# A four-layer graph network on one NeuronCore: the first layer in four passes over k, each k tile of its scattered weights loaded when the quads of edges it needs have landed

## The chip, the core and the metric

The kernel runs on one core of a Trainium2 chip. The metric is the device time of one execution in microseconds (us). TensorE (PE) has a clock with two levels, 1.2 and 2.4 GHz; the profile gives the granted clock as a share of the higher one. VectorE is DVE, ScalarE is ACT, GpSimd is POOL, and SP is the sync engine, which here only issues DMAs.

## What is computed

Four residual layers over 1250 nodes with 1024 features, and 20000 edges that are sorted by `dst`. The first layer builds a dense 1024 x 1024 matrix out of the edges by scatter-add and multiplies by it. The second and third gather neighbours, the fourth does so for eight edge types and ends in a gate.

```
edge_index = stack([src, dst])
h = relu(layernorm(x));  W = zeros(1024, 1024).at[src, dst].add(edge_weight)   # out-of-range pairs drop
x = x + h @ W.T + bias                                       # layer 0: "edge"
h = relu(layernorm(x));  mean0 = segment_sum(h[src], dst) * deg_inv
h = relu(h @ W_self0 + mean0 @ W_neigh0 + b0)                # layer 1a: "self0", "neigh0"
x = x + h @ W_self1 + mean(h) @ W_neigh1 + b1                # layer 1b
x = x + relu(gcn(relu(layernorm(x))));  x = x + gated_rgcn(relu(layernorm(x)))
```

Rows of the scattered table in DRAM are `dst` (the k of the product), columns are `src`. With sorted edges, the edges of one k tile (128 values of `dst`) are consecutive.

## The kernel before

**Tiling.** Nodes are ten tiles of up to 128 rows, features eight k tiles of 128 and two halves of 512 columns. A *group* is one node tile times one half: eight k tiles, each three matmuls of 128 x 512 (high part by high, high by low, low by high, which gives fp32 accuracy with fp32r operands), 24 in all, into one PSUM bank. Groups 0 to 19 are the first layer (half 0 for all ten tiles, then half 1), 20 to 39 self0, 40 to 59 neigh0; then come the 20 sums over neighbours of that layer (`sum_counts`), and so on. Work around a group is put by *places*, four to a group (`PARTS`).

**Edges.** All 20000 edges lie as 125 partitions x 160 columns, and four columns are a *quad*. A loop of 40 turns finds edges with the same (src, dst) in a quad: ACT writes four diagonals (`spread`), PE spreads them over the partitions (`cast`), ACT copies the row out (`copy_row`), DVE compares (`mark`), PE adds equal ones up (`sum_equal`), DVE writes index and value (`take_sums`). POOL then scatters each column with one indirect accumulate DMA: 160 columns of the weights into `wtab`, 160 of ones into `atab` (the adjacency counts by 128 x 1280 rows of destinations), 160 of packed edge codes into `edge_tab`. Quads alternate between two copies of each table, and a quad waits until the one two before it has landed (`sems[q % TABLES]`), since two accumulating DMAs on one address may not overlap. The two copies are added on chip (`sum_raw`).

**Ahead of the first layer.** SP zeroes the tables and loads x; DVE takes the moments of layer 0 behind the loop of quads, then places the edges by node tile (`place_edges`) and compares for the degrees (`make_hot`, 20 batches, each eight small matmuls of PE in `count_batch`); PE turns h (`turn`), ACT and DVE write its high and low parts (`turn_hi`, `turn_lo`). SP loads the first k tiles only when all 160 columns of `wtab` have landed (both waits on `added["w"]`). Each is added, cast to high (`split_wide_hi`, ACT) and its low part taken (`split_wide_lo`, DVE). PE then runs groups 0 and 1 k by k and the rest group by group. `TURN_AT` puts the turns of the next layer between groups: for layer 1 the first chunk of nodes (tiles 0 to 3) lies in group 16, the second (4 to 6) in group 19, the third in group 22.

**Ahead of the neighbour sums.** `load_counts` reads a tile of `atab` when all 160 of its columns have landed, for tiles 0 and 1 in neigh0's half 1, and then one tile ahead in each step of the sums.

## Time and profile before

| | us |
|---|---|
| median of 3 runs | 2790.46 |
| lowest, highest | 2783.07, 2794.8 |
| the profiled execution, its time | 2784.68 |
| its span from first to last instruction | 2782.9 |
| busy in the span: PE, DVE, ACT, POOL | 2523.2, 1241.8, 782.5, 1454.4 |

The profiled execution lies 5.8 us below the median. The page cuts the span into 40 slices of 69.6 us: a digit is the busy share in tenths. The chain of waits goes back from the last instruction to what released it each time; PE holds 82% of it, POOL's scatter into `wtab` 6%. Rows of a timeline give start, duration, engine, line and operation, and in brackets the idle time before it and what ended that. A row with "x4" merges four instructions.

### The profile page before, as it was taken

What the parts mean: (1) busy time and instruction counts of PE and PEld (TensorE: products, weight loads), DVE (VectorE), ACT (ScalarE), POOL (GpSimd) and SP (SyncE); (2) the same over time, 40 slices, a digit from 0 to 9 for tenths busy, and PEclk for the clock granted to TensorE, in tenths of its full rate; (3) what the DMA queues carried; (4) which work ended last, traced back from release to release, by engine and by line L of the source; (5) the groups of instructions that cost most, each with busy time, mean ns of one, the idle gap of its engine ahead of it and who ended that gap; (6) DMA issues with size and microseconds to landing.
All of it is one profiled execution on the core that took longest, in us unless ns stands there. A gap on an engine that the chain in (4) does not pass through costs nothing.

```text
span 2782.9 us, 32265 instructions
## 1 busy us (share of the span) xinstructions
PE 2523.2 (91%) x11586; PEld 1991.8 (72%) x11586; DVE 1241.8 (45%) x2563; ACT 782.5 (28%) x1372; POOL 1454.4 (52%) x1087
## 2 busy tenths in 40 slices
PE   6824069999999999999999999999999999999898
PEld 2313058888788887787878888877888788777576
DVE  7898035312333135336401101144444446877775
ACT  4422013202121121321312111233333333445442
POOL 4788888888888800000077720134344434666666
PEclk7555579999999999999999999999999999999899
DMA  9644565334643326137243223345555555566733
GB/s 298 99 1 1 0 130 107 44 31 69 147 91 57 31 86 198 41 110 241 103 138 102 78 76 105 111 153 162 158 163 158 161 159 150 170 189 204 198 124 121
DMA packets 204744, 331.48 MB, mean 119 GB/s; under 512 B 91500, under 2 KB 92256, under 8 KB 204606
## 3 DMA queue, kind: packets, MB, share of 16 engines
q1 hardware_dynamic: 101566, 236.97, 25.4%
q0 software_dynamic: 103040, 92.68, 21.4%
q8 instruction: 85, 1.39, 0.2%
q14 instruction: 53, 0.43, 0.1%
HBM read 241.10 MB, written 88.44 MB: 118 GB/s over the span
## 4 chain that ended last, share of the span: by engine, by line
PE 82%; POOL 6%; DMA 4%; DVE 4%; issue 3%; ACT 1%; DVEq 0%; SPq 0%; ACTq 0%; POOLq 0%
PE bank L883 82%; POOL wtab L662 6%; DMA wtab<-wsum,idx_w 2%; DMA land<-atab 1%; DVE split L1356 1%; DMA raw<-in_L_gnn_weight 1%; DVE wide L1228 1%; DVE same L1101 1%; DVE acc L1340 1%; DVE counts L1265 0%; DVE before L1105 0%; DMA raw<-wtab 0%; POOL acc L702 0%; POOL x_rows L703 0%; DVE one_hot L1354 0%
## 5 line engine op out<-in xcount | busy, mean ns | idle before, releaser
L883 PE MATMUL bank<-wide,hT_hi 128*128 128x512 f32 (+1 forms) x5360 | 1672.5, 393 | 119.3 <-DVE wide L1228 119.2
L883 PEld LDWEIGHTS bank<-wide,hT_hi 128*128 128x128 f32 (+1 forms) x5360 | 987.6, 186 | 351.4 <-issue 106.3
L883 PE MATMUL bank<-wide,hT_lo 128*128 128x512 f32 (+1 forms) x2680 | 1047.9, 391 | 0.0
L690 POOL DMA_INDIRECT msg<-ytab,row_r x352 | 407.4, 1157 | 614.3 <-DVE split L1356 372.2
L883 PEld LDWEIGHTS bank<-wide,hT_lo 128*128 128x128 f32 (+1 forms) x2680 | 497.8, 186 | 116.0
L1228 DVE TENSOR_TENSOR wide<-raw,wide 128x512 fp32r<-128x512 f32 x268 | 183.6, 703 | 522.3 <-ACT wide L758 522.1
L662 POOL DMA_INDIRECT wtab<-wsum,idx_w x160 | 259.9, 1625 | 93.1 <-issue 44.4
L770 ACT ACTIVATE stage<-bank 128x512 f32<-128x512 f32 (+1 forms) x180 | 107.6, 598 | 673.9 <-PE bank L883 666.5
L813 ACT ACTIVATE split<-msg,inv_r 128x512 fp32r<-128x512 f32 x352 | 247.5, 719 | 165.7 <-PE bank L883 146.6
L669 POOL DMA_INDIRECT edge_tab<-edge_code,edge_pos x160 | 258.8, 1618 | 54.1 <-issue 54.1
L662 POOL DMA_INDIRECT atab<-cnt_a,idx_a x160 | 256.3, 1602 | 48.8 <-issue 48.1
L1356 DVE SCALAR_TENSOR_TENSOR split<-msg,inv_r,split 128x512 fp32r<-128x512 f32 x352 | 262.2, 745 | 10.5 <-ACT split L813 10.5
L1340 DVE TENSOR_TENSOR acc<-bank,acc 128x512 f32 x176 | 121.7, 691 | 322.6 <-PE bank L883 321.7
L758 ACT ACTIVATE wide<-raw 128x512 fp32r<-128x512 f32 x268 | 162.0, 623 | 295.1 <-DVE raw L1224 130.3
L883 PE MATMUL bank<-split,one_hot 128*128 128x512 f32 x704 | 231.7, 414 | 13.2 <-DVE split L1356 13.2
L679 POOL DMA_INDIRECT inv_r<-inv_tab,inv_at x176 | 173.5, 986 | 96.1 <-issue 56.7
L674 POOL IOTA iota_ri<- 128x128 int32 x1 | 0.2, 234 | 371.4 <-DVE acc L1287 371.4
L883 PEld LDWEIGHTS bank<-split,one_hot 128*128 128x128 f32 x704 | 134.6, 195 | 53.3 <-DVE split L1356 20.2
L883 PE MATMUL bank<-hT_lo,counts 128*128 128x512 f32 (+1 forms) x600 | 142.9, 392 | 4.1 <-DVE counts L1265 2.8
L883 PE MATMUL bank<-hT_hi,counts 128*128 128x512 f32 (+1 forms) x600 | 142.7, 392 | 0.0
L1219 DVE TENSOR_TENSOR hT_lo<-bank,hT_hi 128x512 fp32r<-128x512 f32 (+2 forms) x144 | 82.2, 589 | 117.2 <-ACT hT_hi L750 116.4
L883 PEld LDWEIGHTS bank<-hT_lo,counts 128*128 128x128 f32 (+1 forms) x600 | 110.9, 185 | 31.9 <-issue 5.7
(185 smaller groups left out, 1660.3 us busy)
## 6 DMA issues: line engine op xcount, KB each, us to landing
ytab<-stage SPq DMA_DIRECT2D x144, 256.0 KB, 2.6
raw<-in_L_gnn_weight SPq DMA_DIRECT2D x128, 256.0 KB, 5.2
counts_raw<-atab SPq DMA_DIRECT2D x30, 640.0 KB, 4.3
land<-atab SPq DMA_DIRECT2D x30, 640.0 KB, 6.0
x<-acc SPq DMA_DIRECT2D x27, 512.0 KB, 5.1
atab<-zeros SPq DMA_DIRECT2D x2, 6400.0 KB, 54.4
wtab<-zeros SPq DMA_DIRECT2D x2, 4096.0 KB, 23.2
raw<-in_L_gnn_W_self SPq DMA_DIRECT2D x32, 256.0 KB, 4.6
```

Of the source, the lines that this page charges most:

```text
L662: pool.indirect_dma_start(out=tabs[q % TABLES], out_offset=bass.IndirectOffsetOnAxis(ap=idx[:, t:t + 1], axis=0), in_=val[:, t:t + 1], in_ ...
L669: pool.indirect_dma_start(out=edge_tab, out_offset=bass.IndirectOffsetOnAxis(ap=edge_pos[:, t:t + 1], axis=0), in_=edge_code[:, t:t + 1], ...
L679: pool.indirect_dma_start(out=inv_r[:, t:t + 1], out_offset=None, in_=inv_tab, in_offset=bass.IndirectOffsetOnAxis(ap=inv_at[:, t:t + 1], ...
L690: pool.indirect_dma_start(out=msg[:, i % MSG_SLOTS, :], out_offset=None, in_=ytab[half], in_offset=bass.IndirectOffsetOnAxis(ap=row_r[:, t ...
L758: nc.scalar.activation(wide_of(j, 0), raw_of(j), ACT.Copy).then_inc(wide_hi, 1)
L770: nc.scalar.activation(stage[0:r, i % STAGE_SLOTS, :], bank[0:r, :], ACT.Copy).then_inc(evicted, 1)
L813: nc.scalar.activation(split[:, i % SPLIT_SLOTS, 0, :], msg[:, i % MSG_SLOTS, :], ACT.Copy, scale=inv_r[:, t:t + 1]).then_inc(split_hi, 1)
L883: return nc.tensor.matmul(o, l, r, start=start, stop=stop, **kw)
L1219: V.tensor_tensor(hT_lo[:, f, cols], turn_bank[unit % 3][:, 0:WIDTH[c]], hT_hi[:, f, cols].bitcast(FP32), ALU.subtract).then_inc(turned_lo, 1)
L1228: V.tensor_tensor(wide_of(j, 1), raw_of(j), wide_of(j, 0).bitcast(FP32), ALU.subtract).then_inc(wide_lo, 1)
L1340: V.tensor_tensor(into, banks[6 + pair % 2][:, :], into, ALU.add).then_inc(acc_step, 1)
L1356: V.scalar_tensor_tensor(out=split[:, at_slot, 1, :], in0=msg[:, i % MSG_SLOTS, :], scalar=inv_r[:, t:t + 1], in1=split[:, at_slot, 0, :]. ...
```

## The change

The edges lie in another way: column t holds edges 128t to 128t + 127 (157 columns are used of 160). They come in as rows by 12 DMAs (four on SP, eight on ACT) and PE transposes them. A quad now holds 512 consecutive edges, so k tile k is complete when a certain quad has landed. DVE counts that on chip (`count_quads`, behind the loop), SP reads the count (`wait_quads`), and waits for it before each k tile. POOL scatters `wtab` for quads 0 to 32 only (edges with `dst` below 1024 end there by the seed's inputs), then all of `atab`, then the last 25 columns of `wtab`. Quads 0 and 1 go to table 0, quad 2 to table 1, then they alternate.

The first layer goes over k in four passes: k tiles 0 to 3, then 4 and 5, then 6, then 7. Each pass runs all ten node tiles with both halves, and DVE adds each result to `acc` (four banks are used). Node tiles 0 and 1 go k by k in the first pass. The moments of layer 1 for tiles 0 to 3 come inside the last pass on DVE; the turns of layer 1 lie at self0's groups 0, 2 and 5. `place_edges`, `make_hot` and `count_batch` move from ahead of the first layer into self0 and neigh0. Zero fill of `atab` and the load of x are cut into 30 DMAs, two for each landed quad. Four small DVE steps of the loop are merged. `load_counts` of layer 1 moves to later groups and waits by tile. The core of the diff:

```
+PASSES = [(0, 1, 2, 3), (4, 5), (6,), (7,)]
+H1_ROWS = CHUNKS[0][1]
+PLACE_AT = {PARTS * (EDGE_GROUPS + 8) + i + (3 if i > SCAN_STEPS else 0): i for i in range(SCAN_STEPS + 7)}
+HOT_AT = {PARTS * (EDGE_GROUPS + 14) + 1 + 2 * i: i for i in range(BATCHES)}
...
-            for j in range(TABLES):
-                sp.wait_ge(added["w"][j], 16 * (1 + 2 * QUADS))
-            for j in range(SLOTS):
-                load_wide(j)
...
+            for q in range(3 * TILES // 2):
+                sp.wait_ge(added["w"][table_of(q)], landed(table_of(q), q + 1))
+                for i in (2 * q, 2 * q + 1):
+                    step, n = divmod(i, TILES)
+                    if step == 0:
+                        sp.dma_start(acc[0:ROWS[n], n, :], x[P * n:P * n + ROWS[n], :]).then_inc(x_in, 16)
+                    else:
+                        sp.dma_start(atab2[step - 1][n], zeros[:, :]).then_inc(zeroed["a"][step - 1], 16)
...
+            def wait_quads(name, n):
+                counts_then = [sp.value_load(quads_to[0:1, i, n:n + 1], min_val=16, max_val=landed(i, QUADS)) for i in range(TABLES)]
+                for i in range(TABLES):
+                    sp.wait_ge(added[name][i], counts_then[i])
...
+            sp.wait_ge(waits_ready, 1)
+            for k in range(KF - 1):
+                wait_quads("w", k)
+                load_wide(2 * k)
+                load_wide(2 * k + 1)
+            sp.wait_ge(turned, UNITS)
+            sp.dma_start(bias_rows[:, :], all_rows(b10)).then_inc(bias_in, 16)
+            for k in range(KF):
+                load_wide(EDGE_TABLE_TILES + k)
+            wait_quads("w", KF - 1)
+            load_wide(LAST_K)
+            load_wide(LAST_K + 1)
...
+            for q in range(TAIL_QUADS[0]):
+                scatter("w", q, wsum, 0)
+            for q in range(QUADS):
+                scatter("a", q, cnt_a, 0)
+            for q in TAIL_QUADS:
+                scatter("w", q, wsum_tail, TAIL_COL)
...
+            for k in range(4):
+                if k == 3:
+                    for f in range(KF):
+                        turn(0, 1, f)
+                for n in range(2):
+                    for half in range(2):
+                        edge_group(0, n, half, [k])
+            for i, ks in enumerate(PASSES):
+                for n in range(0 if i else 2, TILES):
+                    if i == 0 and n == 3:
+                        for f in range(KF):
+                            turn(0, 2, f)
+                    for half in range(2):
+                        edge_group(i, n, half, ks)
...
+            for n in range(TILES):
+                take_edge(1, n)
+            for half in range(2):
+                split_edge(2 * 6 + half)
+            for n in range(TILES):
+                take_edge(2, n)
+                if n < KF:
+                    split_wide_lo(EDGE_TABLE_TILES + n)
+            for half in range(2):
+                split_edge(LAST_K + half)
+            last = len(PASSES) - 1
+            for n in range(H1_ROWS):
+                take_edge(last, n)
+            for n in range(H1_ROWS):
+                take_moments(1, n)
+                if n:
+                    take_norm(1, n - 1)
+            take_norm(1, H1_ROWS - 1)
+            for n in range(H1_ROWS, TILES):
+                take_edge(last, n)
```

How the order moves at three places. On POOL, the scatters before (the names are table, value, index):

```order
L662 DMA wtab<-wsum,idx_w 1049088x1 x160
L662 DMA atab<-cnt_a,idx_a 1638912x1 x160
L669 DMA edge_tab<-edge_code,edge_pos 23040x1 x160
L674 IOTA iota_ri 128x128
L679 DMA inv_r<-inv_tab,inv_at 128x1 x176
```

and now:

```order
L788 DMA wtab<-wsum,idx 1049088x1 x132
L788 DMA atab<-cnt_a,idx 1638912x1 x157
L788 DMA wtab<-wsum_tail,idx 1049088x1 x25
L802 DMA edge_tab<-edge_code,edge_pos 23040x1 x157
L807 IOTA iota_ri 128x128
```

Twenty-eight columns of `wtab` no longer lie ahead of the weights' load, and `atab` starts that much earlier. On PE, what stands behind the loop of quads, before (the end of the counting of degrees and the start of the turns):

```order
L883 MATMUL bank<-hot_tile,hot_lo 128x80 [waits hot_ready]
L883 MATMUL bank<-hot_tile,hot_lo 128x80 x7
L883 MATMUL bank<-ident,h_rows 128x128 [waits h0_ready]
L883 MATMUL bank<-ident,h_rows 128x128 x11
L883 MATMUL bank<-ident,h_rows 128x128 [waits turned_lo]
```

and now (the count of quads, then the first turns):

```order
L1042 MATMUL bank<-in_tile,ones_b 128x400 [waits tiles_marked,consts]
L1042 MATMUL bank<-in_tile,ones_b 128x400 x3
L1042 MATMUL bank<-ident,h_rows 128x128 [waits h0_ready]
L1042 MATMUL bank<-ident,h_rows 128x128 x11
L1042 MATMUL bank<-ident,h_rows 128x128 [waits turned_lo]
```

The 160 small matmuls are gone from here and stand between groups of self0 and neigh0. On DVE, how the k tiles of the first layer are split, before (`raw` and `wide` are one half of a k tile, raw and split; the rows stand ahead of the whole layer, and the last two are the first results of PE):

```order
L1224 TENSOR_TENSOR raw<-raw 128x512 [waits raw_in7]
L1228 TENSOR_TENSOR wide<-raw,wide 128x512 [waits wide_hi] x2
L1254 TENSOR_TENSOR acc<-bank,acc 128x512 [waits group_done,b0_added]
L1254 TENSOR_TENSOR acc<-bank,acc 128x512 [waits group_done]
L1224 TENSOR_TENSOR raw<-raw 128x512 [waits raw_in8]
```

and now, between the third and the fourth pass:

```order
L1472 TENSOR_TENSOR wide<-raw,wide 128x512 [waits wide_hi]
L1516 TENSOR_TENSOR acc<-bank,acc 128x512 [waits edge_done,acc_done] x2
L1516 TENSOR_TENSOR acc<-bank,acc 98x512 [waits edge_done,acc_done] x2
L1468 TENSOR_TENSOR raw<-raw 128x512 [waits raw_in2]
L1472 TENSOR_TENSOR wide<-raw,wide 128x512 [waits wide_hi]
L1468 TENSOR_TENSOR raw<-raw 128x512 [waits raw_in3]
L1472 TENSOR_TENSOR wide<-raw,wide 128x512 [waits wide_hi]
```

The two halves of the last k tile are split only behind the last addition of the pass before.

## Rows read from the trace of the kernel before

**Rows 1.** The page, busy tenths in 40 slices of the span.

```profile
PE   6824069999999999999999999999999999999898
PEclk7555579999999999999999999999999999999899
```

**Rows 2.** Chain of waits in order of time: start us, us, what.

```profile
357.77 5.25 DMA wtab<-wsum,idx_w
...
364.43 5.21 DMA raw<-wtab
...
371.11 367.14 PE bank L883 x1640
```

**Rows 3.** Timeline of POOL, scatter into wtab: quads 0, 2 and 6 start.

```profile
31.94 1.67 POOL L662 DMA_INDIRECT wtab<-wsum,idx_w  x1 [25.69 <-DMA wtab<-zeros]
...
51.88 1.80 POOL L662 DMA_INDIRECT wtab<-wsum,idx_w  x1 [4.46 <-DMA wtab<-wsum,idx_w]
...
96.78 1.55 POOL L662 DMA_INDIRECT wtab<-wsum,idx_w  x1 [4.42 <-DMA wtab<-wsum,idx_w]
```

**Rows 4.** Stretches, line 662: window, length, POOL busy (count), clock, DMA share, GB/s.

```profile
104.50:359.60 255.10, 214.01 (x132) 0.53 0.48 1
359.60:665.00 305.40, 256.30 (x160) 0.97 0.45 78
```

**Rows 5.** Timeline, the loop of quads: its first steps, its last.

```profile
20.52 1.67 DVE L1101 TENSOR_SCALAR same<-key_row,key 128x512 bf16<-128x512 f32 x4 [2.50 <-ACT key_row L722]
...
22.23 0.63 DVE L1105 TENSOR_TENSOR before<-same,below 128x128 bf16<-128x128 bf16 x4
...
25.32 0.60 ACT L722 ACTIVATE key_row<-bank 128x512 f32<-128x512 f32 x1 [2.04 <-PE bank L883]
...
26.90 2.07 PE L883 MATMUL bank<-diag,ones_f 128*128 128x512 f32 x2 [0.34 <-issue]
...
162.26 0.15 DVE L1120 TENSOR_TENSOR idx_a<-idx_f,spare_a 128x4 int32<-128x4 f32 x1
```

**Rows 6.** Timeline, DVE, PE and ACT between the loop and the first layer.

```profile
162.34 1.28 DVE L1202 BATCH_NORM_STATS2 partial<-acc 128x6 f32<-128x512 f32 x2
...
179.35 1.82 DVE L1128 TENSOR_TENSOR hot_to<-iota,dst_n 128x1600 bf16<-128x1600 f32 x1
...
202.16 1.22 DVE L1174 TENSOR_TENSOR hot_lo<-iota,dst_lo 128x1024 bf16<-128x1024 f32 x1
...
206.04 0.71 PE L883 MATMUL bank<-hot_tile,hot_lo 128*128 128x80 bf16 x8 [1.09 <-DVE hot_tile L1174]
...
241.35 0.60 ACT L750 ACTIVATE hT_hi<-bank 128x512 fp32r<-128x512 f32 x1
...
247.14 3.49 ACT L732 ACTIVATE h_rows<-acc,shift,scale 128x1024 f32<-128x1024 f32 x3
```

**Rows 7.** Timeline, the first k tile split, and triples of matmuls at either clock.

```profile
368.16 0.69 DVE L1224 TENSOR_TENSOR raw<-raw 128x512 f32<-128x512 f32 x1 [90.68 <-DMA raw<-wtab]
...
368.88 0.63 ACT L758 ACTIVATE wide<-raw 128x512 fp32r<-128x512 f32 x1 [103.39 <-DVE raw L1224]
...
372.52 1.05 PE L883 MATMUL bank<-wide,hT_hi 128*128 128x512 f32 x2
...
373.80 1.05 PE L883 MATMUL bank<-wide,hT_hi 128*128 128x512 f32 x2
...
378.81 0.62 PE L883 MATMUL bank<-wide,hT_hi 128*128 128x512 f32 x2
...
379.49 0.62 PE L883 MATMUL bank<-wide,hT_hi 128*128 128x512 f32 x2
```

**Rows 8.** Timeline: a turn of three node tiles, self0's first result, the first sum over neighbours.

```profile
489.17 0.49 PE L883 MATMUL bank<-ident,acc 128*128 128x128 f32 x3
...
494.83 0.68 DVE L1254 TENSOR_TENSOR acc<-bank,bias_rows 128x512 f32<-128x512 f32 x1
...
710.51 4.75 PE L883 MATMUL bank<-hT_lo,counts 128*128 128x512 f32 x20
```

More of the change, by code:

```diff
@@ L102 @@
 ORDER, ACC_NO = [], {}
-for _g in range(GROUPS):
+for _u in range(EDGE_USES):
+    ACC_NO["edge", _u] = len(ACC_NO) + 1
+for _g in range(EDGE_GROUPS, GROUPS):
     if _g in SUMS_AT:
@@ L108, with split_no, table_of, landed @@
     ORDER.append(("group", _g))
-    if BLOCKS[_g // TILES][0] in ("edge", "self0", "self1"):
+    if BLOCKS[_g // TILES][0] in ("self0", "self1"):
         ACC_NO["group", _g] = len(ACC_NO) + 1
 BANK_AT = {use: i for i, use in enumerate(ORDER)}
+LAST_K = EDGE_TABLE_TILES - 2
+SPLIT_ORDER = list(range(LAST_K)) + list(range(EDGE_TABLE_TILES, EDGE_TABLE_TILES + KF)) + [LAST_K, LAST_K + 1]
+SPLIT_NO = {j: i + 1 for i, j in enumerate(SPLIT_ORDER)}
+def split_no(j):
+    return SPLIT_NO.get(j, j + 1)
+def table_of(quad):
+    return (quad + 1) % TABLES if quad else 0
+def landed(j, quads):
+    return 16 * (1 + sum(table_of(t // 4) == j for t in range(min(4 * quads, USED_COLS))))
+TAIL_QUADS = range(FEATURES * EDGES // NODES // (4 * P) + 1, QUADS)
+TAIL_COL = 4 * TAIL_QUADS[0]
 def weight_prep(place):
@@ L260, in build @@
[L260 to L267 removed]
+        iota = prep("iota", [P, EDGE_TILES], FP32)
@@ L429, in wide_of, with done_no, edge_bank, taken_before @@
         def wide_of(j, part):
[L430 removed]
+            return wide[:, slot(j), part, :]
+        def done_no(group):
+            return group - EDGE_GROUPS + 1
         def wide_free(j):
+            if j < EDGE_TABLE_TILES:
+                return edge_done, PASS_USES * (PASS_OF[j // 2] + 1)
             q, k = divmod(j, KF)
[L435 removed]
+            return (wide_used, (KF - 1) * (q - 2) + k + 1) if k < KF - 1 else (group_done, done_no(TILES * (q + 1) - 1))
+        def edge_bank(use):
+            return banks[3 + use % EDGE_BANKS]
         def bank_of(*use):
[L438 removed]
+            return banks[3 + BANK_AT[use] % BANKS]
+        def taken_before(at):
+            if at >= BANKS:
+                return taken(ORDER[at - BANKS])
+            return acc_done, ACC_NO["edge", max(u for u in range(EDGE_USES) if u % EDGE_BANKS == at)]
         def taken(use):
@@ new lines, in scatter @@
+            def scatter(name, q, val, first_col):
+                m, tabs = {"w": (0, wtab), "a": (1, atab)}[name]
+                j = table_of(q)
+                link = added[name][j]
+                if q in (0, 2):
+                    pool.wait_ge(zeroed[name][j], 16 if name == "w" else 16 * TILES)
+                pool.wait_ge(idx_ready, (QUADS if val is wsum_tail else q) + 3)
+                pool.wait_ge(link, landed(j, q))
+                for t in range(4 * q, min(4 * q + 4, USED_COLS)):
+                    pool.indirect_dma_start(
+                        out=tabs[j], out_offset=bass.IndirectOffsetOnAxis(ap=idx[:, m, t:t + 1], axis=0),
+                        in_=val[:, t - first_col:t - first_col + 1], in_offset=None, compute_op=ALU.add).then_inc(link, 16)
@@ L1084, in _ @@
+            for a in range(2):
                 last = V.tensor_copy(by_edge[:, :, a, 2:COLS], w_parts[:, :, :].rearrange("p c t -> p t c"))
@@ L1242, in take @@
                     return
-                if name == "edge":
-                    rest = into
-                    if group == 0:
-                        dve.wait_ge(b0_added, TILES)
                 if name == "self0":
+                    if half == 0 and n < H1_ROWS:
+                        dve.wait_ge(*stored_by(0, n))
                     rest = bias_rows[0:r, HALF * half:HALF * half + HALF]
@@ new lines, in _ @@
+            dve.wait_ge(edge_filled, 16)
+            for f in range(KF):
+                turn_lo(0, 0, f)
+            sum_raw(0)
+            for j in range(1, 2 * 3):
+                sum_raw(j)
+                split_wide_lo(j - 1)
+            split_wide_lo(2 * 3 - 1)
+            for f in range(KF):
+                turn_lo(0, 1, f)
+            for j in range(2 * 3, 2 * 4):
+                split_edge(j)
+            for n in range(TILES):
+                if n == 2:
+                    for f in range(KF):
+                        turn_lo(0, 2, f)
+                take_edge(0, n)
+                if n in (6, 8):
+                    for half in range(2):
+                        split_edge(8 + n - 6 + half)
@@ L1411, in _ @@
                     add_root(group - 1)
-                if part == 0 and 0 < group <= REL:
+                if part == 0 and EDGE_GROUPS < group <= REL:
                     take(group - 1)
```

715 lines of the change are left out of this document (419 added, 296 removed).

## The prediction

> **What bounds the kernel now.** I read the 40 slices first: the granted clock stands at 5 to 7 tenths up to the fifth slice and at 9 from the seventh on, and PE's busy share does the same [rows 1]. So there are two parts: some 370 us in which PE mostly waits, and 2400 us in which it is full. The chain of waits in order of time says where the border is and what releases it: the last quad of the scatter into `wtab` lands at 363.0, its load takes 5.2, and from 371.1 on PE runs 367 us without a break [rows 2]. In the full part only fewer or shorter matmuls would help, and the change has the same. What it can win lies ahead of 371. The stretches of the scatter's line show its rate: 132 columns in 255.1 us, 1.93 us a column, 7.7 a quad, and 160 columns of `atab` in 305.4, 1.91 each, beside a full PE [rows 4]. Nothing but POOL's own pace holds that.
>
> **The sum** follows the new kernel in time up to two marks: the first result of self0 at DVE, at 494.8 before, and the first sum over neighbours, at 710.5 before [rows 8].
>
> *The loop of quads.* Its first compare is at 20.5, its last step ends at 162.4, so a turn takes 3.54 [rows 5]. The first compare now waits for 12 DMAs and PE's transposes, but the diagonals, the spread (2.07) and the copy (0.60) no longer stand behind the masks. No row shows the transposed load; between a start 3 us earlier and 3 us later I take 19. In the loop PE's spread, ACT's copy and DVE's compare (1.67) and mask (0.63) release each other over two turns; four small operations are merged, worth 0.1 to 0.3 a turn. I take 3.35: the loop ends at 153.
>
> *Up to the first product.* DVE then does the codes, one comparison like the 1.82 one, and the count: about 6.4 in all, estimated by operations of 0.2 to 1.8. The moments took from 162.34 to 179.35, 17.0 [rows 5, 6]. That gives 176.5. Placing edges and the 20 batches (179 to 241) are gone from here. The turns of chunk 0 took ACT 5.8, and three h tiles 3.5 [rows 6]; with a cast of 0.63 and a subtraction of 0.69 the first product starts at 187.5. Is its data there? POOL's first quad starts at 24, two compares with masks (2.3 each) and the index behind DVE's first compare (31.9 before, when it waited for the zeros of both tables [rows 3]). Quad 1 now waits until quad 0 has landed: 3 columns, 5.8, and a landing of 5.3, so it starts at 35.5. Then 7.73 a quad: k tile 3 (the 16th quad, by the inputs) has landed at 155, k tiles 4, 5, 6 at 186, 216, 247, and k tile 7 (the 33rd) at 286. The count is ready at about 164, so the loads of k tiles 0 to 3 hide behind moments and turns.
>
> *First pass.* A triple of matmuls takes 1.28 at the low clock and 0.68 at the high one [rows 7]. Twelve triples on node tiles 0 and 1 at the low clock: 15.4, to 203. Then turns of chunk 1, 5.5, and the split of two halves, 2.2 each (0.69, 0.63, 0.69 and gaps [rows 7]), to 213; four triples, to 218; 64 triples at 0.68, 43.6, with 5.5 for the turns of chunk 2 and 3 until the clock is up: 270.
>
> *Second to fourth pass.* 40 triples, 27: 297. Each addition on DVE is 0.69, as the one of raw tiles [rows 7], with a gap of 0.04. Then DVE alone holds the order: it splits k tile 6 behind its last addition, 0.7 and 4.4, so PE has both halves at 302. The third pass is DVE's: two additions and one split of self0's weights per node tile, 2.15, where PE needs 1.36 at the high clock and 2.56 at the low: 20 to 26, I take 22, 324. Splits of k tile 7: 328.5. It landed at 286 and its load is done by 310, so **the scatter has 15 to 40 us of slack there, and DVE's order ends last**. Fourth pass: 8 additions behind PE, 8; moments of four tiles at 1.7, 7; twelve additions, 8.8, for which PE waits since it has only four banks: 352. The turns of chunk 0 and self0's first group, paced by ACT and DVE, another 9: its result at 361, against 494.8. **Gain: 134.**
>
> *What moves into the full part.* Twenty batches of eight small matmuls took 0.71 each at the low clock [rows 6], so 7 to 14 in all, I take 9. DVE's share of a batch is 1.22 and nearly as much again, 2.0; two batches, a result (0.69) and a weight split (0.69) make 5.5 per group where PE takes 8 x 0.68 = 5.45, so PE may wait; nothing hides that if DVE falls behind by more than the two groups that the banks allow. I take 4, bounds 0 and 14. The turns of chunk 1 no longer hide in the first layer; three transposes cost PE 0.24 beyond the matmul beside them (0.49 long, [rows 8]), 2 in all. Together 15. The first sum starts at 710.5 - 134 + 15 = 591.5.
>
> *Does `atab` come in time?* POOL starts on it at 283 and needs 157 columns at 1.91, 300: it has landed at 588. The last tile is wanted nine tiles of two sums (4.6 each) after the first, 83 later. No wait. The edge codes follow behind, before the relations need them. SP's waits on counted quads hold back only what must wait anyway; its 30 paced DMAs end at about 150, ahead of its first load. Register loads on SP are not in the trace: between nothing and 1 us each, 16 of them hide in the same slack.
>
> Behind the sums nothing changes. The profiled execution took 2784.68; less 119 it is 2666. That execution lay 5.8 below the median, so the forecast for the median is **2671**.
>
> **Rules of the Trainium skill.** The row first: after 106 us of waiting PE's first triples took 1.28 apart and were at 0.68 some 8 us later, and in the loop, busy most of the time but with gaps, the granted clock stood at about half [rows 1, 7]. "TensorE: Matmul & The Clock Gate", section "Loop structure matters more than you think", says that the loop nest decides whether the matmuls keep the clock, and that long waits between them lose it. This speaks against a layer in four passes with a wait ahead of each; by that rule the time would be that of the second rival, by the sum above it is 2671.
>
> **The rivals.**
>
> *The scatter ends last, not DVE (0.08).* If the splits and additions run ahead of my order, the fourth pass starts when k tile 7 is there: 286, 5.2 of load, 4.4 of splits, 296, 32 earlier than I have it: 2639. Against it: the additions of 20 results a pass, each of which must be read out before the next splits, are fixed at 0.69.
>
> *PE stays at the low clock (1.2 GHz) through the passes (0.12).* Triples at 1.28 instead of 0.68: 64 and 40 of them, 62, and about 4 in the last two: 2671 + 65 = 2736. For it: the half clock in the gappy loop. Against: the first pass has 44 us of matmuls in a row, five times what it took to rise at 371.
>
> *The counts don't tell k tiles apart (0.05).* If each wait ends only with the 33rd quad, the first product starts at 296 instead of 187.5, with 11 of turns hidden: 98 later, 2769.
>
> *Slower: the wait for the quad two back (0.04).* While x and the zeros were loaded, quads started 11.2 apart instead of 7.7: four quads from 51.88 to 96.78, each after a wait of 4.4 for a landing [rows 3]. If the new layout (512 neighbouring edges, so writes close together) or the paced DMAs make that the pace for good, k tile 7 lands at 404, 85 later on the path, and the last tile of `atab` at 852; the sums end at 869, where before they ended at 710.5 and 20 x 4.6, some 804: 2855. It decides from 10.4 us a quad on, where `atab` ends as late as the sums did. Against it: with a full PE and its weights' loads the pace was 1.91 a column. "DMA: Bandwidth & Descriptors", section "Issuing engines are not separate DMA queues", says that all engines' DMAs interleave on the same 16 DMA engines; the waits of 4.4 agree with it.
>
> **How the numbers follow.** The forecast has 0.70, and 0.01 is left for a gain that is given back in full; its own bounds are 3 for the loop's start, 4 for its pace, 10 for the clock in the first pass, 6 for the passes held by DVE, 14 for the batches: 2645 to 2700. To hold 8 in 10 the range reaches to the first rival and most of the way to the second: 2638 to 2722. About 0.5% is what a measurement of this kernel can tell. All cases but the slow one are faster by more than that: faster 0.95, same 0.01, slower 0.04.
>
> **What would show it.** Right: the first self0 product on PE near 353 and its result at 361; quads 7.7 apart on POOL from the third on; PE's idle time in the third and fourth pass ended by DVE's `wide` and `acc`, not by a DMA; the first sum near 591, and no wait for `atab`. Wrong: triples of 1.28 past 230 (clock); raw tiles of k 7 later than 320 (scatter); PE waiting on `hot_tile` for over 14 in self0 (batches); a first product well after 190, which would say that the chain from the loop over moments to turns is longer than I have it.

## The result and the profile after

| | before | changed |
|---|---|---|
| median of 5 runs each on one chip, us | 2788.75 | 2689.48 |
| lowest, highest | 2783.07, 2794.8 | 2689.1, 2702.76 |
| ratio, 95% interval | | 0.9655 (0.9641 to 0.9668) |
| the profiled execution, its span | 2784.68, 2782.9 | 2702.76, 2701.0 |

The kernel is 99 us faster. I had forecast 2671, so 18 of the gain are missing at the median. The profiled execution of the changed kernel is its slowest: 13 above the median. That matters below.

The page, busy tenths in 40 slices of 67.5 us, against [rows 1]:

```profile
PE   6859799996999999999999999999999999999798
PEclk6559899998999999999999999999999999999799
```

PE stands at 9 from the fourth slice on, but for a 7 in the fifth, where before it did from the seventh. There is also a new hole: a 6 in the tenth slice (608 to 675 us), with the clock at 8. The kernel before has 9 everywhere there. The chain of waits from 559 to 712 us (start, us, what; only the long pieces) shows what is in it:

```profile
559.81 48.26 PE bank L1042 x211
...
608.54 19.69 DMA land<-atab
...
629.85 10.39 DMA land<-atab
...
641.85 16.83 DMA land<-atab
...
660.29 17.68 DMA land<-atab
...
679.70 20.79 PE bank L1042 x80
```

These are the sums over neighbours of layer 1a. Each step needs a tile of counts (`counts`), which DVE adds from two halves. The second half (`land`) can be fetched only when the tile before is added. Its load took 10 to 20 us here; over the 30 of the page the median is 6.3. PE's timeline, rows that DVE's `counts` ended:

```profile
629.97 6.37 PE L1042 MATMUL bank<-hT_lo,counts 128*128 128x512 f32 x20 [12.72 <-DVE counts L1528]
...
641.97 4.81 PE L1042 MATMUL bank<-hT_lo,counts 128*128 128x512 f32 x20 [1.04 <-DVE counts L1528]
...
660.41 2.05 PE L1042 MATMUL bank<-hT_lo,counts 128*128 128x512 f32 x4 [9.04 <-DVE counts L1528]
...
679.70 7.01 PE L1042 MATMUL bank<-hT_lo,counts 128*128 128x512 f32 x20 [8.23 <-DVE counts L1528]
```

That is 31.0 us of waiting. The first and last rows also show 20 matmuls in 6.4 and 7.0 instead of 4.75: the granted clock was 0.74 from 629 to 637 and 0.66 from 679 to 687, after the waits. What else ran then? POOL's timeline at that place:

```profile
604.56 1.55 POOL L788 DMA_INDIRECT atab<-cnt_a,idx  x1 [0.30 <-issue]
606.42 2.28 POOL L788 DMA_INDIRECT wtab<-wsum_tail,idx  x1 [0.30 <-issue]
...
630.89 1.54 POOL L788 DMA_INDIRECT wtab<-wsum_tail,idx  x1 [9.22 <-DMA wtab<-wsum_tail,idx]
...
660.12 1.57 POOL L788 DMA_INDIRECT wtab<-wsum_tail,idx  x1 [6.42 <-DMA wtab<-wsum_tail,idx]
...
667.55 1.55 POOL L788 DMA_INDIRECT wtab<-wsum_tail,idx  x1 [0.30 <-issue]
```

The last column of `atab` was issued at 604.6, just before the bad stretch. What fills the stretch is the **tail**: the last 25 columns of `wtab`, which the forecast passed over. With sorted edges they hold only `dst` of 1024 and more. Such edges go to spare cells behind the table, 512 in all, so each column writes its 128 values into 128 neighbouring cells, 512 bytes. Before the change out-of-range edges were scattered through all 160 columns.

A table of leads makes the rest easy to follow. Each entry is how much earlier than in the profile of before an event comes. The events are DVE's first result of self0 (494.8 there), its first and last result of the sums of layer 1a (715.3 and 804.1), and the end of the span. The changed kernel was profiled a second time, near its median; it is the third row. Each row is one profile, and the runs lie on four chips, on which the kernel before has medians of 2788.75, 2784.39, 2787.66 and 2780.49, so some microseconds of a lead at the end can be the chip's or the execution's.

| kernel | self0 | first sum | last sum | end | time of the 20 results of sums |
|---|---|---|---|---|---|
| forecast | 134 | 119 | 119 | 119 | 89 |
| changed, first profile | 141.9 | 130.2 | 94.0 | 81.9 | 125.0 |
| changed, second profile | 140.1 | 128.3 | 98.0 | 97.4 | 119.1 |
| one count for all k tiles | 37.9 | 13.6 | 3.0 | 0.6 | 99.4 |
| tail left out | 142.5 | 130.6 | 119.1 | 113.2 | 100.3 |
| tail left out, codes held | 142.2 | 130.3 | 124.6 | 120.1 | 94.5 |
| tail to other cells | 143.2 | 131.3 | 124.0 | 124.5 | 96.1 |
| spare cells apart | 142.2 | 130.5 | 130.4 | 130.1 | 88.9 |
| three passes | 155.6 | 143.8 | 119.6 | 122.3 | 113.0 |
| three passes, tail left out, codes held | 154.9 | 143.1 | 142.7 | 134.9 | 89.2 |
| three passes, apart, held | 160.9 | 149.1 | 149.6 | 149.9 | 88.3 |

The first layer gave 8 more than forecast, the way to the sums 3 more. The sums took 30 to 36 back. In the first profile another 12 went after them, among others to a wait of 12 for a load of neigh1's weights; the second profile lost under 1 there, so that belongs to one execution and not to the change.

### The profile page after: what moved, and what is told of

Read it like the earlier page. It is cut to its first block, busy times and chain, and to the rows that moved or that the text cites. A ratio compares the mean times of both kernels' runs of the same rounds, so it can differ in the third digit from the quotient of the medians.

```text
span 2701.0 us, 32317 instructions
## 1 busy us (share of the span) xinstructions
PE 2541.9 (94%) x11598; PEld 1996.9 (74%) x11598; DVE 1265.8 (47%) x2433; ACT 782.4 (29%) x1372; POOL 1360.8 (50%) x1078
## 4 chain that ended last, share of the span: by engine, by line
PE 85%; DVE 7%; DMA 5%; issue 1%; ACT 1%; POOL 0%; DVEq 0%; ACTq 0%; SPq 0%; POOLq 0%
PE bank L1042 85%; DMA land<-atab 3%; DVE wide L1472 1%; DVE same L1345 1%; DVE partial L1446 1%; DVE split L1619 1%; DMA raw<-in_L_gnn_weight 1%; DVE acc L1603 1%; DMA raw<-in_L_gnn_W_neigh 0%; DVE acc L1516 0%; DVE counts L1528 0%; ACT key_row L861 0%; ACT wide L901 0%; DVE hT_lo L1463 0%; DVE before L1349 0%
## 5 line engine op out<-in xcount | busy, mean ns | idle before, releaser
L1042 PE MATMUL bank<-wide,hT_hi 128*128 128x512 f32 (+1 forms) x5440 | 1712.4, 396 | 44.1 <-DVE wide L1472 37.8
L1042 PEld LDWEIGHTS bank<-wide,hT_hi 128*128 128x128 f32 (+1 forms) x5440 | 1006.9, 187 | 284.8 <-DVE wide L1472 28.9
L1042 PE MATMUL bank<-wide,hT_lo 128*128 128x512 f32 (+1 forms) x2720 | 1069.3, 393 | 0.0
L1042 PEld LDWEIGHTS bank<-wide,hT_lo 128*128 128x128 f32 (+1 forms) x2720 | 508.8, 187 | 119.9
L957 ACT ACTIVATE split<-msg,inv_r 128x512 fp32r<-128x512 f32 x352 | 247.5, 719 | 167.3 <-PE bank L1042 143.2
L788 POOL DMA_INDIRECT atab<-cnt_a,idx x157 | 265.1, 1689 | 55.2 <-issue 55.2
L788 POOL DMA_INDIRECT wtab<-wsum,idx x132 | 218.2, 1653 | 61.7 <-issue 38.4
L802 POOL DMA_INDIRECT edge_tab<-edge_code,edge_pos x157 | 161.2, 1027 | 50.6 <-issue 50.6
L1042 PE MATMUL bank<-hT_lo,counts 128*128 128x512 f32 (+1 forms) x600 | 148.6, 403 | 33.0 <-DVE counts L1528 31.7
```

Of the source, the lines that this page charges most:

```text
L788: pool.indirect_dma_start(out=tabs[j], out_offset=bass.IndirectOffsetOnAxis(ap=idx[:, m, t:t + 1], axis=0), in_=val[:, t - first_col:t - f ...
L802: pool.indirect_dma_start(out=edge_tab, out_offset=bass.IndirectOffsetOnAxis(ap=edge_pos[:, t:t + 1], axis=0), in_=edge_code[:, t:t + 1], ...
L957: nc.scalar.activation(split[:, i % SPLIT_SLOTS, 0, :], msg[:, i % MSG_SLOTS, :], ACT.Copy, scale=inv_r[:, t:t + 1]).then_inc(split_hi, 1)
L1042: return nc.tensor.matmul(o, l, r, start=start, stop=stop, **kw)
```

## The experiments

**The tail left out.** Which concurrent work makes the loads slow?

```
-            for q in TAIL_QUADS:
-                scatter("w", q, wsum_tail, TAIL_COL)
```

> The last 25 columns of wtab (edges with dst of 1024 and more, which by these inputs write only into the 512 spare cells behind the table) are not scattered; nothing of the output depends on them. Theory A (these 25 DMAs, each 128 writes into one block of 512 bytes, slow every other DMA of the core while they run): in the profile of the changed kernel the ten steps of the first sums took 36 us longer than before (585.1 to 710.1 against 715.3 to 804.1) just where POOL issued them (606 to 667). Without them these steps take about 89 to 92 again, PE waits for no load of atab by more than 4 us there, and the time falls by 25 to 36, from 2689.5 to 2653 to 2665. Theory B (it is the ten loads of x1 and the loads of atab themselves that collide, as they stand 130 us earlier against the scatter): the steps still take over 110 and the time is within 5 us of 2689.5.

Measured: 2671.57 where the kernel before has 2784.39, ratio 0.959 (0.957 to 0.9609). The changed kernel has 0.9655 and 0.967. So 18 to 22 us come back, less than the 25 to 36 expected. The sums take 100.3, not 89 to 92; four loads of `land` are in the chain, of 13.2, 9.0, 8.4 and 8.3. Theory B fell, A holds in direction, and something is left over.

**The tail sent to other cells.** Same number of accumulating DMAs at the same place, other addresses: is it the DMAs or where they write?

```
-            def scatter(name, q, val, first_col):
+            def scatter(name, q, val, first_col, back=0):
...
-                        out=tabs[j], out_offset=bass.IndirectOffsetOnAxis(ap=idx[:, m, t:t + 1], axis=0),
+                        out=tabs[j], out_offset=bass.IndirectOffsetOnAxis(ap=idx[:, m, t - back:t - back + 1], axis=0),
...
+            pool.wait_ge(hot_used, BATCHES)
             for q in TAIL_QUADS:
-                scatter("w", q, wsum_tail, TAIL_COL)
+                scatter("w", q, wsum_tail, TAIL_COL, TAIL_COL)
```

The value is still that of column t, the index that of column t - `TAIL_COL`. The added wait holds nothing back: the last batch of degrees is over by 500 us, and the tail is issued from 607 on.

> The 25 last columns of wtab are scattered at the same place, by the same number of accumulating DMAs, but to the cells of columns 0 to 24, spread over the whole rows of the first k tiles, which nobody reads any more (the values there are wrong afterwards, the output is not touched). If it is the narrow target (theory A1: all 128 writes of a DMA within 512 bytes), the time is that of the kernel without them, within 4 us, and the first sums take 89 to 94. If any accumulating DMAs at this place do it (theory A2), the time is that of the changed kernel, 2689.5, and the sums take about 125.

Measured: 2665.19, ratio 0.9576 (0.9559 to 0.9592), sums 96.1. The 25 DMAs are there and do no harm that shows beside the run without them (2671.57, intervals that overlap). Theory A2 is out. With the tail's addresses alone changed, 0.9655 and 0.967 become 0.9576: **where the tail writes costs 22 to 26 us.**

**Spare cells 64 bytes apart.** The same question with all work kept, and with every scatter's spare cells moved, not only the tail's:

```
-SPARE = 4 * P
+APART = 16
+SPARE = 4 * P * APART
...
-pool.iota(spare_i[:, :], pattern=[[P, 4]], base=0, channel_multiplier=1)
+pool.iota(spare_i[:, :], pattern=[[P * APART, 4]], base=0, channel_multiplier=APART)
```

> All scatters as in the changed kernel, the tail of wtab in its place and into its spare cells, but neighbouring spare cells are 64 bytes apart instead of 4: the 128 writes of a tail column cover 8 KB instead of 512 bytes. One small DVE operation more. If the narrow target slows the loads, the first sums take 93 to 98 and the time is that of the tail sent to other cells, 0.9576 of the kernel before, 20 us under the changed kernel. If 8 KB is still narrow, it lies between: 5 to 15 under. If it was something else in the other cells (that they lie in the table itself), nothing changes.

and, on the same chip, the changed kernel unaltered:

> The changed kernel once more, unaltered, so that the runs beside it have it on the same chip. 0.9655 of the kernel before, between 0.963 and 0.967. Its ten steps of the first sums took 125 us in the first profile, and 113, 117 and 131 in the profiles of three variants that left the tail of wtab in place; if the profiled execution here is near the median they take 110 to 120.

Measured: 2654.58 and 2687.24 (before: 2780.49), ratios 0.9551 (0.9536 to 0.9565) and 0.967 (0.9649 to 0.969). **The narrow spare cells cost 33 us in all.** That is more than the tail alone, and this edit does more. By the inputs some 23 of the 128 values of each column of `wtab` ahead of the tail also go to spare cells, and `atab` has spare cells too (see the held codes). Each table grows by 30 KB as well, which can move the tables in memory; that was not tried alone. It is also the clearest profile: the lead is 130 at the first sum, at the last and at the end. The transfers between 606 and 668 us, the changed kernel (queue: packets, MB, share of 16 engines; then the loads: count, KB, us to landing):

```profile
q1 hardware_dynamic: 2193, 6.91, 80.3%
q0 software_dynamic: 3294, 0.01, 10.6%
...
counts_raw<-atab SPq DMA_DIRECT2D x4, 640.0 KB, 14.8
land<-atab SPq DMA_DIRECT2D x4, 640.0 KB, 17.3
```

and with the spare cells apart:

```profile
q1 hardware_dynamic: 2962, 10.36, 52.3%
q0 software_dynamic: 4118, 0.02, 13.0%
...
counts_raw<-atab SPq DMA_DIRECT2D x6, 640.0 KB, 4.4
land<-atab SPq DMA_DIRECT2D x6, 640.0 KB, 5.7
```

The stretch is 62 us on 16 engines, 992 us of engine time. A packet of the loads (q1) took 0.803 x 992 / 2193 = 0.36 us with the narrow tail and 0.18 without. POOL's own packets (q0) took 0.03 in both, though POOL waited 16.5 us for landings of the tail in the changed kernel and not at all with the cells apart. The victims are the plain loads that SP issues, and the scatter's own packets hide it: the DMA engines look busy while 6.9 MB move instead of 10.4. The Trainium skill, "DMA: Bandwidth & Descriptors", section "Issuing engines are not separate DMA queues", says that DMAs of all issuing engines interleave on the same 16 engines. The trace agrees: loads of SP landed in 17.3 and in 5.7 us by what POOL's DMAs wrote.

**One count for all k tiles.** What is counting on chip worth?

```
             for k in range(KF - 1):
-                wait_quads("w", k)
+                wait_quads("w", KF - 1)
```

> Every k tile of the first layer waits for the count of the last one (the 33rd quad, landed at about 286), all else as changed. By my sum the first product then starts at about 296 instead of 190, less some 11 us of turns that hide: 95 later, and as the passes behind it no longer wait for anything but DVE, the time is 2689.5 plus 85 to 98: 2775 to 2787, so that nearly the whole gain over the kernel before hangs on the counts. The rival: since DVE's order and not the landing holds the passes from the second on, the passes run together and part of it comes back; then 2750 to 2770.

Measured: 2782.77, ratio 0.9992 (0.9981 to 1.0002): within 2 of the kernel before, in the upper of my two ranges. DVE's first k tile waited for its load, alone, until 294 (timeline of DVE):

```profile
294.34 0.71 DVE L1468 TENSOR_TENSOR raw<-raw 128x512 f32<-128x512 f32 x1 [106.78 <-DMA raw<-wtab]
```

Without the counts the rest of the change shows no gain in time: 37.9 are gained up to self0 and given back behind it. One part of that was not expected. The lead falls from 37.9 at self0 to 13.6 at the sums, 12.6 more than in the changed kernel. The tail (601 to 664 here) now lies under neigh0, and hits a load of its weights (chain of waits):

```profile
599.85 26.79 PE bank L1042 x118
...
626.66 16.82 DMA raw<-in_L_gnn_W_neigh
...
706.73 7.75 DMA land<-atab
```

This load was slow under the tail as those of `atab` were, so the harm does not look peculiar to `atab`.

**Three passes.** Does DVE's order or the landing of k tile 7 end last in the later passes? (SP also loads k tile 7 ahead of self0's weights here, which stood first before.)

```
-PASSES = [(0, 1, 2, 3), (4, 5), (6,), (7,)]
+PASSES = [(0, 1, 2, 3), (4, 5), (6, 7)]
...
             for n in range(TILES):
                 take_edge(1, n)
-            for half in range(2):
-                split_edge(2 * 6 + half)
-            for n in range(TILES):
-                take_edge(2, n)
-                if n < KF:
-                    split_wide_lo(EDGE_TABLE_TILES + n)
+                if n in (5, 7):
+                    split_edge(2 * 6 + (n - 5) // 2)
             for half in range(2):
                 split_edge(LAST_K + half)
...
+            for n in range(TILES):
+                take_edge(last, n)
+                if n < H1_ROWS:
+                    take_moments(1, n)
+                if 1 <= n <= H1_ROWS:
+                    take_norm(1, n - 1)
+                if H1_ROWS <= n < 2 * H1_ROWS:
+                    for i in range(2):
+                        split_wide_lo(EDGE_TABLE_TILES + 2 * (n - H1_ROWS) + i)
```

> Three passes over k instead of four: 0 to 3, then 4 and 5, then 6 and 7 together; k tile 6 is split on DVE between the additions of the second pass, the splits of self0's weights stand behind the moments in the last pass, and the moments of layer 1 between the additions. If DVE's order ends last from the second pass on, as the sum has it (in the profile PE idles 2.9, 4.0 and 5.6 us for it and the third pass goes at 1.8 a tile pair where PE needs 1.36), 20 additions of 0.6 less and no wait between the passes bring the first result of self0 from 352.9 to about 334 and the time to 2665 to 2675. If the landing of k tile 7 ends last, which the pass over k tile 6 alone hides, PE waits 5 to 8 us ahead of the third pass and the time stays within 5 of 2689.5.

Measured: 2672.61, ratio 0.9606 (0.9587 to 0.9625), self0's first result at 339.2 instead of 352.9. In four passes DVE's order did end last, as the sum had it. But of the hoped-for 19 only 13.7 came, since now the landing shows (timeline of DVE, k tile 7):

```profile
296.87 0.69 DVE L1467 TENSOR_TENSOR raw<-raw 128x512 f32<-128x512 f32 x1 [4.98 <-DMA raw<-wtab]
...
300.32 0.69 DVE L1467 TENSOR_TENSOR raw<-raw 128x512 f32<-128x512 f32 x1 [1.37 <-DMA raw<-wtab]
```

**One batch of degrees.** What does the counting of degrees cost in the full part?

```
-BATCHES = EDGE_COLS // BATCH
+BATCHES = 1
...
-DEGREES_AT = max(HOT_AT) + 3
+DEGREES_AT = PARTS * (EDGE_GROUPS + 14) + 1 + 2 * 19 + 3
```

> The degrees are counted over the first 8 of the 160 columns of edges only (one batch of make_hot and count_batch instead of 20), so they are wrong and the rest runs on wrong divisors; all else as changed. From the first result of self0 to the first result of the sums the profile of the changed kernel takes 232.2 us (352.9 to 585.1), before it took 220.5 (494.8 to 715.3). The sum had 15 for what moves into the full part: 13 for the batches, 2 for turns. If that is right, the stretch takes 219 to 222 here. If the batches hide and the 11.7 come from elsewhere (place_edges, turns), it stays over 228. The sums then start some 11 us earlier, still against the scatter of atab, and the time falls by 5 to 12, to 2678 to 2685 where the changed kernel has 2689.

Measured: 223.6 us between the two results (353.8 to 577.4) instead of 232.2: the other 19 batches cost 8.6, and 3.1 over the kernel before remain for the rest. The forecast had 13 and 2. The time is 2686.29 (before 2787.66), ratio 0.962 (0.9595 to 0.9646), against 0.9655 and 0.967, so the 8.6 do not show clearly at the end: the sums took 131 in that profile, with one load of 28.5. In that profile the lead carried into the tail's stretch was lost again.

**Unpaced.** Does the pacing of x and the zeros matter?

```
             for q in range(3 * TILES // 2):
-                sp.wait_ge(added["w"][table_of(q)], landed(table_of(q), q + 1))
                 for i in (2 * q, 2 * q + 1):
```

> The 30 DMAs of x and of the zeros of atab are issued at once instead of two for each landed quad, as in the kernel before. There quads were 11.2 us apart while bulk loads ran, instead of 7.7. If the sum is right, four to six quads are slowed by 3.5, the 33rd lands 14 to 20 us later, at 300 to 306 instead of 286, and its load is there by 311, still ahead of DVE's first use at 314: the first result of self0 moves by under 3 us from 352.9 and the time stays within 5 of 2689. The rival, that the landing has no slack, moves both by 14 to 20: 2703 to 2709. A third way: x now comes earlier, so nothing at DVE waits for it, but the 12 rows of edges come later behind the bulk; then the first compare moves from 20.1 to over 25 and all with it.

Measured: 2687.77, ratio 0.9644 (0.9629 to 0.966), self0's first result at 351.5, first compare at 20.05. The time is as expected, for another reason: the quads are not slowed at all. POOL's timeline, starts of quads 2 to 5 under the bulk loads:

```profile
47.02 1.83 POOL L787 DMA_INDIRECT wtab<-wsum,idx  x1 [0.30 <-issue]
54.89 1.55 POOL L787 DMA_INDIRECT wtab<-wsum,idx  x1 [0.30 <-issue]
62.85 1.55 POOL L787 DMA_INDIRECT wtab<-wsum,idx  x1 [0.30 <-issue]
70.44 1.55 POOL L787 DMA_INDIRECT wtab<-wsum,idx  x1 [0.30 <-issue]
```

7.8 apart, where the kernel before had 11.2 [rows 3]. It was thus not the bulk loads alone that made the landings late there, and the waits of 4.4, which the prediction set beside the interleaving of all DMAs, are no evidence for it. Between 20 and 286 us (266 on 16 engines, 4256 us of engine time) the scatter's packets (q0) take 34.8% for 17181 packets in the kernel before and 22.2% for 18864 in the changed one: 0.086 us a packet before and 0.050 now. That consecutive edges, whose cells lie in a few neighbouring rows of the table, are the cause is argued, not tried alone. The slack that I claimed for the scatter was not put to the test by this run either.

**Held codes.** Is it narrow scatters in general? The columns of edge codes are narrow too, and with the tail gone they run beside the sums.

```
             pool.wait_ge(edge_filled, 16)
+            pool.wait_ge(sums_done, SUM_GROUPS)
             for t in range(USED_COLS):
```

With three passes, tail left out:

> Three passes as in the run on passes, the tail of wtab not scattered, and the scatter of the edge codes held until the 20 sums of layer 1a are done. Without the tail the edge codes ran beside those sums, and their columns are as narrow as the tail's (128 neighbouring edges, sorted by node tile, go to neighbouring cells); three waits of 8.3 to 9.0 for loads of atab stood there, and the time was 6 us over that of the spread tail. If narrow scatters of any kind slow the loads, the first sums take 90 to 97 instead of 100.3, and the time is 2650 to 2657 (three passes 2672.6, less 15 for the tail, less 4 to 6). If the plain scatter does no harm, only the first two add up: 2656 to 2660, with the sums at 98 to 101.

With four passes, tail left out, so that the hold is the only difference from the first experiment:

> Four passes, the tail of wtab left out (as in the first experiment), and the edge codes held until the first sums are done: the one edit to that experiment. If the edge codes' narrow columns cost what is left there (100.3 against 88.8), the sums take 89 to 92 and the ratio falls from 0.959 to 0.954 to 0.955. If they are harmless, it stays at 0.958 to 0.960, and the 20 us between it and the run with three passes would be all due to the passes.

Measured: 2647.36 (before 2787.66), ratio 0.9493 (0.948 to 0.9507), sums 89.2; and 2665.45 (before 2780.49), ratio 0.9591 (0.9577 to 0.9605), sums 94.5. With four passes the hold moves the ratio by 0.0001, though its profile shows 5.8 less in the sums. So holding the codes has no effect that these runs can tell, and that narrow plain scatters do harm is not shown. The three passes alone cannot make up the 0.0098 between the two either: self0 leads by 12.7, some 0.0046. Two things speak for harm by the codes all the same: the sums took 99.4 in the kernel with one count, where the tail was over and only the codes ran beside them, and a hold would merely move the harm to a later load. But with spare cells apart the codes follow the tail just as closely and nothing is lost.

Part of what is left has a place. One narrow column remains in every kernel with the spare cells close together: the last of `atab`'s 157 columns holds 32 edges, and its other 96 values go to spare cells. In the kernel with the tail left out and the codes held it took 12.2 us to land where the column before it took 7.4; with the cells apart the two took 6.9 and 6.7. It is on its way just before SP issues a load of `land`, behind ten loads of x1. The chain of waits of these two kernels, held codes first, has that load so:

```profile
608.38 12.56 DMA land<-atab
```

```profile
608.23 8.36 DMA land<-atab
```

The load is 13.2 long in the run without a tail and 12.2 with the tail elsewhere, so 4 to 5 of the 6 to 11 us by which these kernels are slower in the sums lie at this one load. With three passes, tail left out and codes held, the x1 loads come at 587, ahead of that column, and no load of `land` took over 8.7. That the last column of `atab` is the cause is argued, not tried alone. Behind the sums the kernels without the tail's DMAs have a load of W_self in the chain of waits, of 7.5 to 8.7 us at 723 to 747; in those that scatter the tail elsewhere or apart it is not there. Why stays open.

**x1 spread over the steps.**

```
-                    if a == 0 and d == 3:
+                    if a == 0 and 3 <= d < 8:
                         sp.wait_ge(y0_lo, TILES)
-                        for n in range(TILES):
+                        for n in (2 * d - 6, 2 * d - 5):
```

> As the run with three passes and held edge codes, and the ten loads of x1 are issued two a step in five steps of the sums instead of all in one. In every profile so far the load of atab behind them took 12 to 13 us (19.7 with the tail), and PE waited 4 to 8 for it. If those loads are the cause, that wait goes: 4 to 8 less than the run beside it. If the wait belongs to the step as such (two tiles of atab in a row, one landing area), nothing changes, within 2.

Measured: 2651.4, ratio 0.9509 (0.9495 to 0.9524), against 0.9493 beside it: no gain, and the two intervals overlap. The wait had already gone in that run's neighbour (8.7 us to landing, PE waits 1.7 in all the sums), so the ten x1 loads in one step do not cause it by themselves. Whether they share in it where the last column of `atab` lands beside them, this run cannot tell.

**All of it together, nothing left out:** three passes, spare cells apart, codes held.

> A version that keeps all the work: three passes, spare cells 64 bytes apart with the tail of wtab scattered, and the edge codes held until the sums of layer 1a are done. It should be as fast as three passes with the tail left out: 0.9493 of the kernel before, within 0.0015, some 44 us under the changed kernel, with the first sums at 89 to 92. If the spread tail costs its own 3 to 5 us in the sums, as the other cells did (96.1 against 89.2), though there the edge codes began beside the last steps, it is 0.951.

Measured: **2634.9, ratio 0.9478 (0.9464 to 0.9492)**, 52 under the changed kernel and 146 under the one before. Self0's first result is at 333.9. Against three passes alone this is 5.3 earlier: k tile 7 is there when DVE gets to it (timeline of DVE).

```profile
291.32 0.69 DVE L1517 TENSOR_TENSOR acc<-bank,acc 98x512 f32<-98x512 f32 x1 [1.05 <-PE bank L1043]
291.93 0.68 DVE L1469 TENSOR_TENSOR raw<-raw 128x512 f32<-128x512 f32 x1
293.31 0.69 DVE L1473 TENSOR_TENSOR wide<-raw,wide 128x512 fp32r<-128x512 f32 x1 [0.70 <-ACT wide L900]
```

Nearly all edges in the last quad of the weights have a `dst` of 1024 or more, so that quad is almost as narrow as the tail (by the inputs 489 of its 512 values go to spare cells). Three passes with the tail left out, codes held and narrow spare cells have 339.9, so it is the spare cells that bring the 5 to 6 us here, not the hold.

## Why the prediction was right, and where not

**The chain up to the first product** held: first compare 20.1 (19), end of the loop 156.0 (153), first split at 189.6, first product at 190.4 (187.5). Rows of the changed kernel's timeline:

```profile
20.12 1.67 DVE L1345 TENSOR_SCALAR same<-key_row,key 128x512 bf16<-128x512 f32 x4
21.83 0.42 DVE L1349 TENSOR_TENSOR before<-same,below 128x512 bf16<-128x512 bf16 x1
...
155.96 0.15 DVE L1360 TENSOR_TENSOR idx<-idx_f,spare 128x8 int32<-128x8 f32 x1
...
190.40 1.19 PE L1042 MATMUL bank<-wide,hT_hi 128*128 128x512 f32 x2 [5.41 <-DVE wide L1472]
```

The merged steps are at line 1349, 0.42 for the 0.63 of [rows 5]. The three late microseconds come from the start (1.1) and from the pace of the loop.

**The passes** were overpriced, by 8 at self0's result (352.9 for 361). The second pass ended at 291 instead of 297, and the third was DVE's, as forecast, but at 1.80 for two additions and a split, not 2.15:

```profile
300.24 0.68 DVE L1472 TENSOR_TENSOR wide<-raw,wide 128x512 fp32r<-128x512 f32 x1
300.83 1.28 DVE L1516 TENSOR_TENSOR acc<-bank,acc 128x512 f32<-128x512 f32 x2
302.03 0.68 DVE L1472 TENSOR_TENSOR wide<-raw,wide 128x512 fp32r<-128x512 f32 x1
...
314.02 0.67 DVE L1468 TENSOR_TENSOR raw<-raw 128x512 f32<-128x512 f32 x1
```

Operations of DVE in a row overlap: 0.69 long, they start 0.60 apart. I had added 0.04 to the length of each where 0.09 goes off. DVE did not wait for k tile 7 (the last row, no wait), so the rival in which the scatter ends last did not occur. It sat close: with three passes DVE waited 6.4 for it, where the forecast had 15 to 40 of slack for four.

**The clock.** The rival at the low clock did not occur, but the waits between the passes cost some of it. Stretches of the changed kernel (window, length, then busy us and count of PE, PEld, DVE, ACT, POOL; clock, DMA share, GB/s):

```profile
232.00:265.00 33.00, 33.00 (x147) 26.65 (x146) 19.43 (x26) 2.53 (x4) 28.13 (x17) 1.00 0.24 1
265.00:291.00 26.00, 25.97 (x115) 20.83 (x113) 13.41 (x20) 0.00 (x0) 21.74 (x15) 1.00 0.69 101
291.00:315.00 24.00, 16.63 (x60) 11.54 (x60) 20.91 (x34) 6.11 (x11) 13.92 (x10) 0.93 0.48 89
315.00:345.00 30.00, 22.23 (x78) 17.00 (x79) 23.48 (x46) 8.62 (x14) 25.12 (x17) 0.77 0.64 166
```

After waits of 2.9, 4.0 and 5.6 us PE's triples took up to 1.28 for a while and then 0.68 again. The section of the Trainium skill quoted in the prediction ("TensorE: Matmul & The Clock Gate", "Loop structure matters more than you think") is borne out in kind, not in the 65 us of the rival: the gappy passes have 0.93 and 0.77, the dense ones 1.00.

**What moves into the full part**: 11.7 between self0's first result and that of the sums, for my 15; the batches are 8.6 of it where I had 13.

**The counts** tell the k tiles apart (106.8 us of waiting when they don't), and quads are 7.85 apart on average from the third on (7.7 forecast); the slower rival did not come near.

**The step that failed** is the one behind the sums' start: "Does `atab` come in time? [...] No wait", and with it the gain of 119 carried unchanged to the end. The `atab` scatter came later than forecast: its last column was issued at 604.6 and took 14.2 to land, where I had it landed at 588. It was still ahead of the last tile's load, at 691.8. But I checked only when the data would be in the table, not what else would be on the DMA engines while it is loaded. I had listed the 28 columns that leave the weights' path as a saving, and never asked where 25 of them go and to which addresses. By where they write they cost 22 to 26 us, and the narrow spare cells as a whole 33; the forecast had nothing for either. That hid some 9 to 11 us by which I had underrated the gain ahead of the sums. 2671 against 2689 is the difference of two errors, and that the time fell within my range is in part luck. With the spare cells apart the change gives 0.9551, which times the 2790.46 I started from is 2665.

## What to carry to other kernels

When work is moved off a critical path, look up what it will run beside, and price it by what it does to the others there, not by its own duration. Sorting or regrouping indices changes the addresses of the discarded elements as well: give spare cells room (64 bytes apart was enough here), since beside scatters whose 128 writes fall within 512 bytes the packets of plain loads took twice as long (0.36 us for 0.18). A few microseconds of DVE order between passes are visible as PE's idle time plus a lower clock behind it (0.93 and 0.77 here), so three denser passes beat four that wait more finely for data (13.7 us earlier at self0's first result).

## What was not expected of the hardware

- Beside small accumulating writes to 128 neighbouring cells (25 columns in 62 us) the packets of plain loads took 0.36 us instead of 0.18 and 640 KB landed in 17.3 us instead of 5.7, while the scatter's own packets stayed at 0.03. The mechanism inside the memory or the engines is not shown.
- That harm varies between executions: the sums took 113 to 131 in the five profiles with the narrow tail under them (three passes, unpaced, both of the changed kernel, one batch), and the changed kernel's times spread over 13 to 14 us, where the one with spare cells apart spreads over 5. With five runs each, and 11 for the kernel without a tail, this is a hint only.
- Leaving 25 DMAs out (0.959) was not faster than sending them elsewhere (0.9576) or keeping them with all spare cells apart (0.9551). The narrow last column of `atab`, which only the last of the three spreads, may be part of it; the rest is open.
